# Where the causal mask is added: on TensorE per score row, or on VectorE with the row maximum

**Trace summary.** One profiled execution on the slowest core, in us unless ns is written; L12 is line 12 of the kernel. 1 busy time (PEld: TensorE's weight loads), 2 busy tenths in 40 slices (PEclk: granted clock), 3 DMA queues, 4 the chain that ended last, 5 costly groups with the idle time before them and its releaser, 6 DMA issues. The chain is left out here.

```text
span 2523.4 us, 34047 instructions
## 1 busy us (share of the span) xinstructions
PE 2335.3 (93%) x12534; PEld 1769.6 (70%) x12534; DVE 1403.2 (56%) x2495; ACT 1106.1 (44%) x1884; POOL 1121.4 (44%) x660
## 2 busy tenths in 40 slices
PE   6989999986999968999998989999999999949998
PEld 2369999964777646998896667777776777725554
DVE  4677888874222215455665865466456555453332
ACT  3476777721111114443443554646456464521121
POOL 0458999902232312443454445454545535203443
PEclk8899999997999988999999999999999999979999
DMA  3593362229212121000001000000000001055222
GB/s 114 211 359 100 119 262 80 93 99 301 36 31 34 30 68 51 1 1 1 1 1 51 26 1 19 24 1 19 1 23 1 20 9 34 1 174 147 45 45 32
DMA packets 108899, 168.29 MB, mean 67 GB/s; under 512 B 30658, under 2 KB 77762, under 8 KB 106692
## 3 DMA queue, kind: packets, MB, share of 16 engines
q1 hardware_dynamic: 93764, 145.35, 16.5%
q0 software_dynamic: 14976, 20.78, 5.1%
HBM read 118.57 MB, written 47.60 MB: 66 GB/s over the span
## 5 line engine op out<-in xcount | busy, mean ns | idle before, releaser
L672 POOL TENSOR_TENSOR mb_dbx<-mb_ud,mb_bb 128x1024 f32<-128x1024 f32 x128 | 302.9, 2372 | 74.6 <-DVE mb_h L522 35.7
L522 DVE TENSOR_TENSOR_SCAN mb_h<-ps,mb_dbx 128x1024 f32<-128x1024 f32 x128 | 292.2, 2288 | 55.8 <-ACT ps L635 44.0
L2372 PE MATMUL ps<-a_eT,a_v 128*128 128x512 f32 x576 | 296.3, 596 | 4.8 <-ACT a_eT L2249 4.8
L2205 POOL TENSOR_TENSOR a_e<-a_e,a_rc 128x1024 f32<-128x1024 f32 (+5 forms) x144 | 189.0, 1320 | 247.6 <-DVE a_rc L2121 247.2
L2131 DVE TENSOR_REDUCE a_mx<-ps 128x1 f32<-128x1024 f32 (+7 forms) x256 | 192.7, 753 | 158.5 <-PE ps L2351 157.4
L2249 ACT ACTIVATE a_eT<-ps 128x512 f32<-128x512 f32 x288 | 171.2, 594 | 243.5 <-PE ps L2362 242.8
L815 PE MATMUL ps<-mb_dg,mb_hts 128*128 128x128 f32 x2048 | 252.2, 277 | 5.2 <-DMA mb_dg<-mb_ddiag 4.8
L815 PEld LDWEIGHTS ps<-mb_dg,mb_hts 128*128 128x128 f32 x2048 | 240.8, 193 | 6.9 <-DMA mb_dg<-mb_ddiag 5.0
L1300 DVE COPY e_work<-ps 128x256 f32<-128x256 f32 x78 | 33.2, 425 | 356.8 <-PE ps L1127 356.8
L1877 POOL TENSOR_TENSOR a_elo<-a_e,a_ehi 128x1024 fp32r<-128x1024 f32 x48 | 117.7, 2452 | 221.4 <-ACT a_ehi L1730 115.9
L2233 ACT ACTIVATE a_e<-ps,a_nb 128x1024 f32<-128x1024 f32 (+5 forms) x192 | 156.2, 814 | 80.8 <-DVE a_nb L2132 73.9
(11 more groups left out here) (393 smaller groups left out, 5381.1 us busy)
## 6 DMA issues: line engine op xcount, KB each, us to landing
mb_bb<-mb_db_rows SPq DMA_DIRECT2D x16, 1024.0 KB, 10.2
mb_dg<-mb_ddiag SPq DMA_DIRECT2D x15, 1024.0 KB, 12.2
e_wg<-in_g SPq DMA_DIRECT2D x8, 688.0 KB, 9.7
e_wu<-in_u SPq DMA_DIRECT2D x8, 688.0 KB, 10.6
e_wd<-in_d SPq DMA_DIRECT2D x8, 640.0 KB, 9.2
mb_ddiag<-mb_dbx SPq DMA_DIRECT2D x8, 512.0 KB, 3.7
mb_xz<-mb_dxa SPq DMA_DIRECT2D x8, 512.0 KB, 3.7
e_rows<-raw SPq DMA_DIRECT2D x2, 2048.0 KB, 8.9
```

Of the source, the lines that this page charges most:

```text
L522: dve.tensor_tensor_scan(h[:, at % 2, :], pair(at % 2), dbx[:, at % 2, :], 0.0, ALU.mult, ALU.add).then_inc(s_h, 1)
L672: pool.tensor_tensor(dbx[:, at % 2, :], ud[:, kk % 2, 0, :], bb[:, n, :], ALU.mult).then_inc(s_dbx, 1)
L2205: pool.tensor_tensor(probs(i, h), probs(i, h), rc[:, q:q + 1].to_broadcast([P, (i + 1) * P]), ALU.mult).then_inc(s["en"], 1)
L2372: mm = pe.matmul(ps[:, 6 + rows[u, i] % 2, :], v[:, j, u % 2, :], eT[:, k % ER, :], start=(j == 0), stop=(j == i))
```

**Timings so far.**

| What | us |
|---|---|
| median of three runs | 2527.81 |
| span of the profiled execution | 2523.4 |
| TensorE busy over the span | 2335.3 (93%) |
| VectorE busy over the span | 1403.2 (56%) |
| the stage with score rows (first mask product to last) | 1342.3 to 2183.8 |
| 1700 to 1800 us: TensorE, VectorE, ScalarE, GpSimd busy | 99.39, 64.04, 55.83, 51.91 |
| 1800 to 1900 us: the same | 100.00, 54.57, 53.01, 43.56 |
| 2000 to 2100 us: the same | 99.48, 55.46, 54.54, 47.16 |
| all 256 row maxima (line 2131) | 192.7 busy, mean 753 ns; 158.5 idle before them |

**Computes.**

```python
q = apply_rope((x @ wq).reshape(b, s, 16, 128), cos, sin)
k = apply_rope((x @ wk).reshape(b, s, 4, 128), cos, sin)
v = (x @ wv).reshape(b, s, 4, 128)
scores = einsum('bqhd,bkhd->bhqk', q, repeat(k, 4)) / sqrt(128)
scores = where(tril(ones(s, s)), scores, finfo.min)
probs = softmax(scores, -1)
out = einsum('bhqk,bkhd->bqhd', probs, repeat(v, 4)).reshape(b, s, 2048) @ wo
```

**Change tried.** The bf16 copies of the mask and of the identity and the mask product are gone. A mask tile of 1024 fp32 columns (zeros, and the 128 mask columns at its end) is written once by GpSimd. VectorE's maximum becomes one `tensor_tensor_reduce`, which adds the end of that tile that fits the row to the scores, writes the sum back to the same place in PSUM and gives the maximum of it.

```diff
+        mask = sb("mask", [P, L])
@@ vector
+            dve.wait_ge(s["mask"], 2)
...
                     dve.wait_ge(s["unit"], done[what, u, i, h])
-                    own(dve.reduce_max(mx[:, q:q + 1], pair(n, (i + 1) * P), AX_X))
+                    own(dve.tensor_tensor_reduce(pair(n, (i + 1) * P), pair(n, (i + 1) * P), mask[:, L - (i + 1) * P:L], 1.0, -3e38,
+                                                 ALU.add, ALU.max, mx[:, q:q + 1]))
                     dve.tensor_scalar(nb[:, q:q + 1], mx[:, q:q + 1], -SCALE, None, ALU.mult).then_inc(s["nb"], 1)
@@ gpsimd
+            pool.memset(mask[:, 0:L - P], 0.0).then_inc(s["mask"], 1)
+            pool.tensor_copy(mask[:, L - P:L], pre.mask_f).then_inc(s["mask"], 1)
@@ tensor
                     for t in range(-(-w // 512)):
                         c0, c1 = t * 512, min(w, t * 512 + 512)
-                        last = c1 == w
                         for x_, y_ in THREE:
                             mm = pe.matmul(ps[:, o + t, 0:c1 - c0], qT[x_][j][:, i * P:(i + 1) * P], kT[y_][:, c0:c1],
-                                           start=(x_ == y_), stop=(x_ == LO and not last))
-                        if last:
-                            mm = pe.matmul(ps[:, o + t, c1 - c0 - P:c1 - c0], ident_b[:, :], mask[:, :],
-                                           start=False, stop=True)
+                                           start=(x_ == y_), stop=(x_ == LO))
                     mm.then_inc(s["unit"], 1)
```

More of the change, by code:

```diff
@@ L1424, in __init__ @@
         self.qT = [[q[:, 1, :], *(w[:, h, :] for h in range(REP - 1))] for q, w in zip(self.qk, self.wm)]
-        self.mask, self.ident_b = sb("mask", [P, P], BF16), sb("ident_b", [P, P], BF16)
         sizes = (("w_s", KC * WC), ("cos", L), ("sin", L), ("nwb", D), ("mask_f", P))
@@ L1497, in attn1 @@
         s_rot, s_turned, s_rh, s_roped = sem("rot"), sem("turned"), sem("rh"), sem("roped")
-        s_next, s_nh, s_nl, s_bf = sem("next"), sem("nh"), sem("nl"), sem("bf")
+        s_next, s_nh, s_nl = sem("next"), sem("nh"), sem("nl")
         block = ctx.enter_context(nc.Block())
@@ L1790, in scaled @@
                 norm.scaled(hs[:, TB + 4 * q:TB + 4 * q + 4, :], 4 * q, 4, pre.nwb).then_inc(s_xn, 1)
-            def small():
-                dve.tensor_copy(pre.mask[:, :], pre.mask_f)
-                dve.tensor_copy(pre.ident_b[:, :], ident[:, :]).then_inc(s_bf, 1)
             chores = {0: [lambda: stats1(0), lambda: stats1(1), lambda: norm.spread(1, False), lambda: fold(0), lambda: norm.inverse(1, 2),
@@ L1806, in _ @@
                           lambda: norm.stats(hs, 0, TB), lambda: norm.spread(0, True), lambda: None, lambda: None, lambda: None,
-                          lambda: norm.inverse(0, 4), lambda: scaled(0), lambda: (scaled(1), small())]}
+                          lambda: norm.inverse(0, 4), lambda: scaled(0), lambda: scaled(1)]}
             def value_rows(b, h, m):
@@ L1908, in attn2 @@
         SCALE = 1.0 / float(np.sqrt(HD))
-        nrm, hs, nwb, w_s, cos, sin, mask, ident_b = g.nrm, pre.hs, pre.nwb, pre.w_s, pre.cos, pre.sin, pre.mask, pre.ident_b
+        nrm, hs, nwb, w_s, cos, sin = g.nrm, pre.hs, pre.nwb, pre.w_s, pre.cos, pre.sin
         wo_s = sb("wo", [P, 2, REP, D])
@@ L1925, in attn2 @@
                  "v", "nb", "e", "rc", "en", "en_last", "xout", "xin", "spare", "wo_in",
-                 "tp", "eT", "o", "ao", "wo", "hs")
+                 "tp", "eT", "o", "ao", "wo", "hs", "mask")
         s = {n: sem(n) for n in names}
```

**Predicted.** TensorE was taken to bound the grouped-query attention stage. 2527.8 us less 17.9 us for the removed mask products plus 5.4 us of longer waits gave 2515.3 us; predicted 2515 us, between 2508 and 2533.

**After the run.** New time over old: 0.9945, so faster.

| | before | after |
|---|---|---|
| median, us | 2527.4 (4 runs) | 2513.6 (4 runs, 2511.72 to 2515.47) |
| ratio, 95% interval | | 0.9945 (0.9931 to 0.996) |
| span of the profiled execution, us | 2523.4 | 2512.8 |
| grouped-query attention stage, us | 877.9 | 865.4 |

The kernel is 13.8 us faster. "The stage" is from here on the stretch from the start of the first score product on TensorE to the end of the last output product, in one profile. Ahead of it 1340.9 us pass before the change and 1343.4 after; behind it 304.6 and 304.0. So 12.5 us come from the stage.

A forecast was written before the change was run, and what follows sets the result against it.

The forecast's parts named there:

- the first term: TensorE's stream in the attention stage: removing one bf16 mask product of 0.07 us from each of 256 rows saves 17.9 us.
- The second term: Way from scores to exponential: 0.12 us longer at 45 TensorE waits for a freed bank, 5.4 us given back.
- the pass itself: VectorE over the scores: adding the mask and writing back takes no longer than the maximum alone, 1224 against 1220 ns.
- the feared slow pass: VectorE's pass half as long again (0.38 us), 45 us lost against 18, ending near 2555 us; slower by over 0.2%: 0.19.
- the second instruction that reads the maximum: VectorE after its pass: if the maximum leaves through an accumulator, reading it costs 0.19 us, as ScalarE's such read does.
- 45 waits for a freed bank: TensorE waits for the exponential to free a bank, 35 + 10 times; each grows 0.12 us, 5.4 us in all.
- VectorE's idle time would hold the added work: VectorE in the attention stage: 256 x 0.19 = 49 us more work over 842 us fits its idle time before the maxima.

The follow-up runs named there:

- the square of four kernels: Mask product kept or left out, VectorE's plain maximum or mask-adding pass; stage 877.9 (before), 880.5 (product put back), 862.6 (product left out alone), 865.4 us (changed kernel).

**Why the prediction was right.**

**The main cause.** The kernel became 13.8 us faster (2527.4 to 2513.6 us, ratio 0.9945) because the bf16 mask product of each of 256 score rows left TensorE's stream, in an attention stage (first score product to last output product) most of which TensorE bounds. With that product left out alone and VectorE's plain maximum kept, the kernel took 2511.8 us against 2527.2, and the stage 862.6 us against 877.9. With the product put back behind VectorE's new pass, the kernel took 2530.4 us, and the stage 880.5 us against the changed kernel's 865.4. So the product is worth 15.3 or 15.1 us, whichever way VectorE works.

**The sum was right, its two terms were both too large.** The forecast was 2515.3 us: 17.9 us off TensorE's stream, 5.4 us given back by longer waits, 12.5 us in all. The stage shrank by 12.5 us. The mechanism was the one forecast, but the closeness is luck: the first term came out as 15.2 us and the second as 2.7, and the two errors of 2.7 us cancel.

**The first term** took 0.07 us times 256, all of it as gain. TensorE's busy time fell by 17.5 us when the product alone was left out (849.88 to 832.38 us), so the price of one was read rightly. The step that failed was that all of it lies in a stage that TensorE bounds. In the first 145 us of the stage TensorE has 21.6 of its 28.0 idle us, about half of them in waits for VectorE, which is busy for 110 us (76%) there. The 36 products of that part, 2.5 us by that price, brought only 0.7 us with the product left out alone, and the changed kernel was 0.6 us later there than before. TensorE's busy time in that part fell by 2.1 us (123.85 to 121.71), so most of what left its stream became waiting. In the rest, which TensorE fills to 99%, the other 220 products brought 14.6 us, 0.066 us each. An average over the later stretches had been taken for the whole stage.

**The second term** had the pass itself right: adding, writing back to PSUM and taking the maximum takes 1227 ns for 1024 columns against 1220 for the maximum alone, so the feared slow pass (2555 us) did not come. The Trainium skill says in "VectorE: DVE Perf Modes", section "Why PSUM operands drop a tier", that any PSUM operand holds an fp32 pass to the plain rate of the engine; the trace agrees, for the product from PSUM and SBUF takes 1224 ns too, and VectorE's product with a scalar of 1024 fp32 columns takes 1284 ns from PSUM (line 476, before) against 754 within SBUF (line 2124). It also foresaw the second instruction that reads the maximum, but priced it by ScalarE's 0.19 us as if all of it came on top. It takes 0.14 us and starts while the pass still runs: from the start of a 896-column pass to the bias it is 1.19 us instead of 1.13, 0.06 us more. The 5.4 us given back measured 2.7 us (2.8 without the product, 2.6 with it). That the forecast term came within a factor of about two is luck too. It was 45 waits for a freed bank times a way from scores to exponential that is 0.12 us longer, the read less the 0.07 us by which the vanished product lets VectorE start sooner. By the measured lengths, 0.06 us less 0.07 us, that form gives nothing, and still the cost was paid. Whether the read alone makes it or also the writing back to PSUM, no run told apart.

**That VectorE's idle time would hold the added work was wrong as a rule**, though it did little harm here, where the change added 11 us to VectorE's busy time in the stage (520.9 to 532.3 us) and not the 49 us forecast. One more 128x1 instruction per row, 0.14 us each, put behind the bias, out of the way from the scores to the exponential, made the changed kernel take 2523.2 us and its stage 873.7 us, 8.3 us more. In front of the bias it took 2528.3 us, the stage 878.2 us, 12.8 us more, which eats the whole gain of the change. VectorE was busy for only 568 of those 878 us.

How much of VectorE's delay reaches TensorE depends on the part of the stage. In the first 145 us the change's own 0.06 us per row cost 1.1 to 1.3 us for 36 rows, half of what is added or more; the extra instruction, which holds VectorE for 0.18 us behind the bias and for 0.19 us in front of it, cost 3.0 and 4.4 us. In the rest, 220 rows, the costs are 1.5, 5.3 and 8.4 us: 0.11, 0.13 and 0.20 of what is added. Over the whole stage that is 0.18, 0.18 and 0.26. The forecast's 45 waits in 256 rows are 0.18 too, but that is a coincidence of two unlike parts, and the instruction behind the bias shows that waits for a freed bank are not the only place where VectorE's delay reaches TensorE. With it, TensorE waited longer mainly for ScalarE's copy of the transposed probabilities (9.3 to 13.7 us before weight loads, 6.8 to 9.4 before products). Which of VectorE's next instructions passes the delay on (the reciprocal, the next maximum, the output sums) no run told apart.

**The 1.3 us between the timed gain (13.8) and the gain of the stage (12.5)** are within the interval of the ratio, and no cause was found or needed for them. The profiled changed kernel entered the stage 2.5 us late; the same kernel in a second profile entered it 0.6 us late. In the seven profiles the first score starts between 1340.4 and 1345.4 us; 1.4 us of the latest are a wait for the mask tile that its experiment added.

**What to carry to other kernels.**

An operand on the engine that bounds a stage can go to an engine that already passes over the same data: the pass of VectorE over PSUM took no longer with an add and a write-back than as a bare maximum. Price such a move stretch by stretch, not for the whole stage by its best stretches: at the start of this stage TensorE was idle for 15% of the time, waiting for other engines, and there the change gained nothing. And do not count on idle time of the helping engine: 0.18 us per row of tiny work cost 8.3 us although VectorE was idle for a third of the stage.

**What was not expected of the hardware.**

The read of VectorE's accumulator overlaps the end of its pass: it is listed with 140 ns, but moves the next instruction by 0.06 us. A dependent 128x1 instruction of the same listed length (0.14 us) moves it by 0.18 us.

TensorE's granted clock is not 1.00 throughout the stage; its mean there is 0.99 before the change. In all seven profiles it falls for short stretches within the first 145 us to the lower of its two levels, 1.2 GHz. In total these are 10.2 us in the kernel before and with the product put back, 13.7 us in both profiles of the changed kernel, and 17.1 us with the product left out alone and with the extra instruction in either place. It does not go by VectorE's work: with the product left out alone VectorE has the least of it. The largest such loss is in the kernel with the instruction in front of the bias. Three stretches of 10 us in that kernel, columns as in the result section:

```profile
1384.90:1394.90 10.00, 8.28 (x41) 5.76 (x40) 8.79 (x32) 5.07 (x12) 4.17 (x4) 1.00 0.63 210
1394.90:1404.90 10.00, 8.62 (x44) 6.00 (x43) 7.53 (x28) 8.19 (x14) 2.93 (x2) 1.00 0.01 2
1404.90:1414.90 10.00, 8.20 (x31) 5.15 (x29) 9.48 (x41) 5.28 (x16) 5.57 (x6) 0.72 0.01 2
```

Then the stretch at the lower level alone:

```profile
1409.30:1416.10 6.80, 6.75 (x17) 4.49 (x18) 5.96 (x33) 3.79 (x14) 3.36 (x6) 0.50 0.12 41
```

Before it TensorE was busy for 83 to 86% of two stretches of 10 us and VectorE for 95% of the next. In the same stretch of the changed kernel the clock stayed at 1.00:

```profile
1403.40:1413.40 10.00, 7.34 (x39) 4.83 (x38) 9.23 (x39) 5.91 (x19) 6.29 (x8) 1.00 0.09 13
```

What the clock adds to the costs above can be estimated. In the first 145 us TensorE is busy at the lower level for 15.8 us with the instruction in front of the bias, 14.4 us with it behind, and 10.4 us in the changed kernel. Half of the difference, 2.7 and 2.0 us, is an upper estimate of the clock's share, out of 4.4 and 3.0 us in that part. The 8.4 and 5.3 us of the rest came at a granted clock of 1.00. In the square of four kernels the same estimate changes no difference by more than 0.7 us. A longer busy time of TensorE is no proof of a slower clock: in the rest it grew from 711.07 to 713.72 us with the instruction in front of the bias, at 1.00.
